# Down products in whole blocks and row-tile halves, and scores made for two heads at a time

## What was changed

The hidden rows are taken in another order. Of an expert's 336 rows, 256 fill two whole blocks; 64 more fill half a block, whose other half (64 partitions) belongs to its neighbour; the last 16 go with those of the seven other experts into one shared block, number 10. `down` now works on a pair of experts: two products on half the rows each, into banks 2 and 3, then two whole blocks for each expert. The shared block is scaled by the scores ahead of its product: `spread` (ScalarE) widens the scores, `share` (TensorE) transposes them, `lift` (VectorE) multiplies the activation by them, and its product is added to the sum as it is. Banks 2 and 3 serve `down` in every batch; before, bank 3 did so in batch 3 only. The ring of activations has 9 buffers in place of 6.

In batch 0 alone, `by_query`, `max_` and `score` work on two heads at a time, alternating between banks 4, 5 and banks 6, 7. The `ORDER` lists of all engines are written anew to fit; some semaphores are merged to make room.

```diff
-def first(e):
-
-    return e * I // P
-
-
-def last(e):
-
-    return (e * I + I - 1) // P
-
-
-def users(n):
-
-    return min(E8 - 1, (P * n + P - 1) // I)
-
-
-PIECE = [(e, n) for e in range(E8) for n in range(first(e), last(e) + 1)]
+SHARED = 10
+REST = 16
+
+
+def start_of(pair):
+
+    return 5 * pair + (pair > 1)
+
+
+def rows_of(n):
+
+    if n == SHARED:
+        return [e * I + I - REST + h for e in range(E8) for h in range(REST)]
+    pair, k = divmod(n - (n > SHARED), 5)
+    if k == 0:
+        return [(2 * pair + a) * I + 2 * P + h for a in range(2) for h in range(P // 2)]
+    return [(2 * pair + (k - 1) // 2) * I + (k - 1) % 2 * P + h for h in range(P)]
+
+
+PARTS, RING = 9, 9
+
+
+def expert_of(k):
+
+    return None if k == 4 else k - (k > 4)
+
+
+def final_part(n):
+
+    if n == SHARED:
+        return 4
+    pair, k = divmod(n - (n > SHARED), 5)
+    return 2 * pair + (pair > 1) + (k > 2)
+
+
...
-                dnb = sb("dnb", [P, len(PIECE) * D])
-                ld[name] = dnb[:, :].rearrange("p (a c) -> p a c", a=len(PIECE))
+                dnb = sb("dnb", [P, NB * D])
+                ld[name] = dnb[:, :].rearrange("p (a c) -> p a c", a=NB)
...
+        avb = sb("avb", [P, (RING - 6) * 256])
...
-        av = Sb[:, 1536:3072].rearrange("p (a c) -> p a c", a=6)
+        av = [Sb[:, 1536 + 256 * k:1792 + 256 * k] for k in range(6)] + [avb[:, 256 * k:256 * k + 256] for k in range(RING - 6)]
+        wide = sb("wide", [P, 2 * P])
...
-        def DOWN_BANK(b, e):
-            return 2 + e % 2 if b == 3 else 2
+        def DOWN_BANK(k):
+            e = expert_of(k)
+            return 2 if e is None else 2 + e % 2
+
+        SPLIT = (0,)
+
+        def shares(b):
+
+            return sum(8 if n in SPLIT else 4 for n in range(b))
 
...
-                act.wait_ge(sem("s2_psum"), g + 1)
+                act.wait_ge(sem("s2_psum"), shares(b) + (k if b in SPLIT else k // 2) + 1)
...
+            def spread(b, _):
+                act.wait_ge(sem("score_ready"), b + 1)
+                if b >= 1:
+                    act.wait_ge(sem("share_psum"), b)
+                act.activation(wide[:, :].rearrange("p (s r) -> p s r", r=REST), score[:, b % 2, :].unsqueeze(2).broadcast_to([P, 2 * E8, REST]),
+                               ACT.Copy).then_inc(sem("wide_ready"), 1)
 
...
-                if m >= 6:
-                    act.wait_ge(sem("y3_psum"), (m - 6) // NB * E8 + users((m - 6) % NB) + 1)
-                act.activation(av[:, m % 6, :], ps[:, GATE_BANK(m), 0:256], ACT.Silu).then_inc(sem("gate_ready"), 1)
+                if m >= RING:
+                    act.wait_ge(sem("y3_psum"), (m - RING) // NB * PARTS + final_part((m - RING) % NB) + 1)
+                act.activation(av[m % RING], ps[:, GATE_BANK(m), 0:256], ACT.Silu).then_inc(sem("gate_ready"), 1)
...
-            def max_(b, g):
-                v.wait_ge(sem("s1_psum"), b * 4 + g + 1)
-                v.tensor_reduce(mx[:, :, 4 * g:4 * g + 4].rearrange("p t r -> p r t"),
-                                ps[:, 4:8, :].rearrange("p r (t k) -> p r t k", t=2), AX, ALU.max)\
-                    .then_inc(sem("mx_ready"), 1)
+            def max_(b, i):
+                v.wait_ge(sem("s1_psum"), shares(b) + i + 1)
+                if b in SPLIT:
+                    g, h = divmod(i, 2)
+                    v.tensor_reduce(mx[:, :, 4 * g + 2 * h:4 * g + 2 * h + 2].rearrange("p t r -> p r t"),
+                                    ps[:, 4 + 2 * h:6 + 2 * h, :].rearrange("p r (t k) -> p r t k", t=2), AX, ALU.max)\
+                        .then_inc(sem("mx_ready"), 1)
+                else:
+                    v.tensor_reduce(mx[:, :, 4 * i:4 * i + 4].rearrange("p t r -> p r t"),
+                                    ps[:, 4:8, :].rearrange("p r (t k) -> p r t k", t=2), AX, ALU.max)\
+                        .then_inc(sem("mx_ready"), 1)
 
             def neg_max(b, _):
-                v.wait_ge(sem("mx_ready"), b * 4 + 4)
+                v.wait_ge(sem("mx_ready"), shares(b + 1))
                 v.tensor_scalar(qk[:, :, :, DK], mx[:, :, :], -1.0, None, ALU.mult).then_inc(sem("mrep_ready"), 1)
 
...
+            def lift(b, _):
+
+                m = b * NB + SHARED
+                v.wait_ge(sem("av_ready"), m + 1)
+                v.wait_ge(sem("share_psum"), b + 1)
+                v.tensor_tensor(av[m % RING], av[m % RING], ps[:, 2, 256:512], ALU.mult).then_inc(sem("lifted"), 1)
+
+            def gather(b, k):
+
+                e = expert_of(k)
+                v.wait_ge(sem("y3_psum"), b * PARTS + k + 1)
+                if k == 0 and b >= 1:
                     v.wait_ge(sem("x4_ready"), b)
+                y = ps[:, DOWN_BANK(k), 0:2 * D].rearrange("p (t d) -> p t d", t=2)
                 for t in range(2):
-                    y = ps[:, DOWN_BANK(b, e), t * D:t * D + D]
+                    if e is None:
+                        continue
                     w = score[:, b % 2, t * E8 + e:t * E8 + e + 1]
                     if e == 0:
-                        i = v.tensor_scalar(macc[:, t, :], y, w, None, ALU.mult)
+                        i = v.tensor_scalar(macc[:, t, :], y[:, t, :], w, None, ALU.mult)
                     else:
-                        i = v.scalar_tensor_tensor(macc[:, t, :], y, w, macc[:, t, :], ALU.mult, ALU.add)
+                        i = v.scalar_tensor_tensor(macc[:, t, :], y[:, t, :], w, macc[:, t, :], ALU.mult, ALU.add)
+                if e is None:
+                    i = v.tensor_tensor(macc[:, :, :], y, macc[:, :, :], ALU.add)
                 i.then_inc(sem("y3_used"), 1)
-                v.wait_ge(sem("y3_used"), b * E8 + e + 1)
+                v.wait_ge(sem("y3_used"), b * PARTS + k + 1)
 
...
-            def by_query(b, g):
-
-                if g == 0:
+            def by_query(b, i):
+
+                ahead = 2 if b in SPLIT else 1
+                if i < ahead:
                     pe.wait_ge(sem("QT_ready"), b + 1)
                 else:
-                    pe.wait_ge(sem("mx_ready"), b * 4 + g)
+                    pe.wait_ge(sem("mx_ready"), shares(b) + i - ahead + 1)
+                g, rows = (i // 2, range(i % 2 * 2, i % 2 * 2 + 2)) if b in SPLIT else (i, range(4))
                 for t in range(2):
-                    for r in range(4):
+                    for r in rows:
                         row = slice(HW * r, HW * r + HW)
-                        i = mm(ps[:, 4 + r, t * 256:t * 256 + 256], QT[row, g, t * P:t * P + P], KT[row, g, b * L:b * L + L])
-                i.then_inc(sem("s1_psum"), 1)
+                        n = mm(ps[:, 4 + r, t * 256:t * 256 + 256], QT[row, g, t * P:t * P + P], KT[row, g, b * L:b * L + L])
+                n.then_inc(sem("s1_psum"), 1)
 
...
-            def score_(b, g):
-
-                if g == 0:
+            def score_(b, i):
+
+                split = b in SPLIT
+                if i < (2 if split else 1):
                     pe.wait_ge(sem("mT_ready"), b + 1)
                 else:
-                    pe.wait_ge(sem("p_ready"), 8 * b + 2 * g)
+                    pe.wait_ge(sem("p_ready"), 8 * b + (i - 1 if split else 2 * i))
+                g, rows = (i // 2, range(i % 2 * 2, i % 2 * 2 + 2)) if split else (i, range(4))
                 for k in range(2):
-                    for r in range(4):
+                    for r in rows:
                         row = slice(HW * r, HW * r + HW)
-                        i = mm(ps[:, 4 + r, k * 256:k * 256 + 256], KT[row, g, b * L + k * P:b * L + k * P + P], QT[row, g, :])
-                i.then_inc(sem("s2_psum"), 1)
+                        n = mm(ps[:, 4 + r, k * 256:k * 256 + 256], KT[row, g, b * L + k * P:b * L + k * P + P], QT[row, g, :])
+                n.then_inc(sem("s2_psum"), 1)
 
...
-            def down(b, e):
-                m = b * E8 + e
-                pe.wait_ge(sem("av_ready"), b * NB + last(e) + 1)
-                bank = DOWN_BANK(b, e)
-                claim(bank, "y3_used", m + 1)
+            def share(b, _):
+
+                pe.wait_ge(sem("wide_ready"), b + 1)
+                claim(2, "lifted", b + 1)
                 for t in range(2):
-                    for n in range(first(e), last(e) + 1):
-                        i = mm(ps[:, bank, t * D:t * D + D], av[:, (b * NB + n) % 6, t * P:t * P + P],
-                               ld["dn"][:, PIECE.index((e, n)), :], n == first(e), n == last(e))
-                i.then_inc(sem("y3_psum"), 1)
+                    i = pe.transpose(ps[:, 2, 256 + t * P:256 + t * P + P], wide[:, t * P:t * P + P], ident[:, :])
+                i.then_inc(sem("share_psum"), 1)
+
+            def down(b, k):
+
+                if k == 2:
+                    pe.wait_ge(sem("lifted"), b + 1)
+                    claim(2, "y3_used", b * PARTS + 5)
+                    for t in range(2):
+                        i = mm(ps[:, 2, t * D:t * D + D], av[(b * NB + SHARED) % RING][:, t * P:t * P + P], ld["dn"][:, SHARED, :])
```

(106 more changed lines are left out.)

87 lines of the change are left out of this document (23 added, 64 removed).

## The program it belongs to

```
def _L1_xattn_ref(x, y, W_q, b_q, W_kv, b_kv, W_o, b_o, x_pos, y_pos):
    ...
    q = apply_rope(q, cos_q, sin_q)      # 16 heads of 8
    k = apply_rope(k, cos_k, sin_k)
    scores = jnp.einsum('bhqd,bhkd->bhqk', q, k) * scale
    attn = jax.nn.softmax(scores, axis=-1)
    out = jnp.einsum('bhqk,bhkd->bhqd', attn, v)
    ...
def _L1_ffn_ref(hidden_states, ...):
    probs = jax.nn.softmax(jnp.einsum('bsh,eh->bse', hidden_states, router_w), axis=-1)
    ...
    scores = jnp.where(mask, probs, 0.0)
    out = jnp.zeros_like(hidden_states)
    for e in range(E):                   # 8 experts
        g = jnp.einsum('bsh,ih->bsi', hidden_states, gate_w[e])   # i: 336
        u = jnp.einsum('bsh,ih->bsi', hidden_states, up_w[e])
        y = jnp.einsum('bsi,hi->bsh', jax.nn.silu(g) * u, down_w[e])
        out = out + scores[..., e:e + 1] * y
```

## Baseline

| | before |
|---|---|
| time, median of 3 runs | 401.76 us |
| time of the profiled execution | 395.57 us |
| its span | 393.8 us |
| mean granted TensorE clock | 0.948 |
| PE (TensorE matmul) busy | 362.4 us, 92% |
| DVE (VectorE) busy | 296.2 us, 75% |
| ACT (ScalarE) busy | 203.7 us, 52% |
| POOL (GpSimd) busy | 102.5 us, 26% |
| chain that ended last | PE 73%, DVE 18%, ACT 5%, issue 4% |

### Its profile

The page is one execution under the profiler, slowest core; times in us unless marked ns, Lnnn a source line. Parts: engine busy times, 40 slices in busy tenths (PEclk is TensorE's granted clock), DMA queues, the critical chain, the costliest instruction groups (busy, mean ns, idle before and its releaser), DMA issues.

```text
span 393.8 us, 8554 instructions
## 1 busy us (share of the span) xinstructions
PE 362.4 (92%) x3080; PEld 293.9 (75%) x3080; DVE 296.2 (75%) x1223; ACT 203.7 (52%) x411; POOL 102.5 (26%) x243
## 2 busy tenths in 40 slices
PE   8988889999965679699999999999999999999996
PEld 6967665578944467477787988787787876787995
DVE  6899789899998798789998879997227652345643
ACT  3563447720521047257786256668763679736421
POOL 5810203001630015426142783221326100020000
PEclk9999999985596669999999999999999999999999
DMA  7990000000032000000000000000000000000000
GB/s 239 334 347 2 2 2 3 0 2 2 0 103 86 2 0 4 0 2 2 1 2 2 2 0 2 2 13 2 2 2 0 2 17 0 2 2 13 2 0 14
DMA packets 6007, 11.95 MB, mean 30 GB/s; under 512 B 1869, under 2 KB 4429, under 8 KB 5454
## 3 DMA queue, kind: packets, MB, share of 16 engines
q1 hardware_dynamic: 5966, 11.41, 8.3%
HBM read 10.89 MB, written 0.52 MB: 29 GB/s over the span
## 4 chain that ended last, share of the span: by engine, by line
PE 73%; DVE 18%; ACT 5%; issue 4%; POOL 0%; DVEq 0%; POOLq 0%
PE ps L1266 69%; DVE mx L1172 2%; PE ps L1548 2%; DVE tix L1002 1%; DVE Y L1098 1%; DVE Xb L1108 1%; DVE top L995 1%; ACT probs L724 1%; ACT L625 1%; PE ps L1607 1%; ACT Sb L529 1%; DVE Xb L1085 1%; DVE xnb L1232 1%; DVE Gb L952 1%; DVE Sb L831 0%
## 5 line engine op out<-in xcount | busy, mean ns | idle before, releaser
L1266 PE MATMUL ps<-dnb,Sb 128*128 128x128 f32 x448 | 55.8, 277 | 0.2
L1266 PEld LDWEIGHTS ps<-dnb,Sb 128*128 128x128 f32 x448 | 53.6, 192 | 3.2 <-issue 1.1
L1266 PEld LDWEIGHTS ps<-Y,Xb 128*128 128x128 f16 x640 | 44.5, 166 | 9.8 <-issue 6.5
L625 ACT ACT_TABLE_LOAD x38 | 48.8, 1283 | 0.7
L1266 PE MATMUL ps<-Y,Xb 128*128 128x32 f16 (+1 forms) x640 | 46.9, 239 | 1.8 <-DVE Xb L1108 1.2
L767 ACT ACTIVATE Sb<-ps 128x256 f32<-128x256 f32 x84 | 31.1, 381 | 32.4 <-PE ps L1266 32.1
L529 ACT ACTIVATE Sb<-ps 128x256 f32<-128x256 f32 (+2 forms) x54 | 26.3, 493 | 37.4 <-PE ps L1266 20.4
L1266 PE MATMUL ps<-ctxTb,sb_guT 128*128 128x256 f32 x168 | 43.1, 388 | 0.7 <-DVE Sb L1242 0.6
L1232 DVE SCALAR_TENSOR_TENSOR xnb<-ps,score,xnb 128x128 f32<-128x128 f32 x56 | 17.0, 346 | 35.4 <-PE ps L1266 35.4
L1266 PE MATMUL ps<-Xb,sb_guT 128*128 128x256 f32 x168 | 41.6, 386 | 0.4 <-DVE Sb L1242 0.4
L1108 DVE TENSOR_TENSOR Xb<-elT,grid 128x2048 f16<-128x2048 f16 x32 | 39.4, 1239 | 1.6 <-PE ps L1266 1.2
(11 more groups left out here) (289 smaller groups left out, 660.1 us busy)
## 6 DMA issues: line engine op xcount, KB each, us to landing
sb_guT<-in_guT SPq DMA_DIRECT2D x1, 2688.0 KB
dnb<-in_dn SPq DMA_DIRECT2D x1, 1792.0 KB
simb<-in_w_q SPq DMA_DIRECT2D x1, 1024.0 KB, 6.5
simb<-in_w_qT SPq DMA_DIRECT2D x1, 1024.0 KB, 7.5
Gb<-in_dft SPq DMA_DIRECT2D x2, 256.0 KB, 3.2
Gb<-in_ctx SPq DMA_DIRECT2D x1, 512.0 KB, 3.6
sb_x<-in_x SPq DMA_DIRECT2D x1, 512.0 KB, 5.0
sb_downT<-in_downT SPq DMA_DIRECT2D x1, 512.0 KB, 9.6
```

Of the source, the lines that this page charges most:

```text
L625: act.activation(sm[:, 63:64], tg[:, 0:1], func).then_inc(sem("table_ready"), 1)
L1266: return pe.matmul(o, l, r, start=start, stop=stop)
```

## Timing with the edit

Slower: a run takes 4.1% more time than it did.

The changed kernel takes 413.07 us, the median of 4 runs (412.54 to 414.37). The kernel before took 400.18 us, the median of 4 runs (395.75 to 402.22), and the ratio is 1.0407 with a 95% interval of 1.0361 to 1.0454: 4% slower, where 389 us was forecast.

The account below looks back on a forecast made before the run. TensorE was taken as nearly never idle from about 178 us to the end, so work removed there comes off almost whole. Sum: 401.8 - 12 (down products) - 3 (score gaps) + 2 (waits) = 389 us; 383 to 396, 8 chances in 10.

Parts of the forecast that it names:

- the split gains 3 us: Batch 0's scores: with two pairs of banks, one fills while the other is reduced; four gaps of about 1.7 us, counted 3 us.
- 44 slots in place of 56, so 12.0 us less: Down products, per batch: if two halves run side by side, 12 fewer slots, times 4 batches times 0.249 us.
- The other case that the forecast named: Down products: were the halves serial, 52 slots a batch would save only 4.0 us.
- ahead of 178 us only batch 0's attention has TensorE waiting: Before 178 us, only the first batch's attention has TensorE waiting: 6.82 us busy of 10 between 128 and 138 us.
- The 2 us for new waits of TensorE: Given back: short VectorE and ScalarE instructions, and TensorE waits as each pair of experts claims banks 2 and 3; 2 us.
- a way to a slower kernel near 415 us: Each of 20 down steps stalls TensorE about a microsecond for bank 3, with serial halves: time ends near 415 us.

## Afterwards

### Why the prediction was wrong

The forecast was 389 us and faster; measured were 413.07 us, slower than before by a ratio of 1.0407. The largest part is the split of batch 0's scores into steps of two heads, which doubled TensorE's time for these products: it makes batch 0's attention 9.90 us longer of the 17.80 us that the profiled span grew (52.40 against 42.50 us). With the split alone added to the kernel before, the time rose from 397.73 to 405.26 us and that stretch to 50.02 us. With the split alone undone in the changed kernel the stretch was back at 45.25 us, though the kernel still took 411.18 us, as the stretch ahead of it, with the same program, took 133.42 us in that profile in place of 127.56. Second is the new order of the early steps: 4.75 us in this profile, and by itself it raised the time from 396.95 to 404.89 us, as much as the split did. Which of the two costs more in the median is therefore not settled. The down products, which were to give 12 us, took nothing off the time: the stretch of the expert layer is 3.15 us longer.

**The step that failed first: the split gains 3 us.** The forecast saw that VectorE's maxima and TensorE's products alternate, and counted the gaps that would close. They did close: in the pass of the maxima TensorE's idle time fell from 6.77 to 3.18 us. But the forecast left the price of the products themselves as it was, and did not ask what a step on two of the four row tiles (32 rows of the array each) costs. Standing alone, it costs as much as one on four: 8 instructions took 1.13 us where 16 take 1.15 us, both at 2.4 GHz. Only where a step on the other two tiles came right behind did the two run side by side. So the score products of batch 0 went from 6.62 to 10.41 us in the pass of the maxima, which ate what the overlap gained, and from 5.32 to 13.00 us in the pass that makes the scores again, where TensorE, not VectorE, ended last. There the granted clock also stayed at 1.2 GHz for most of the pass, and a step took 2.08 us. That the low clock goes with the idle tiles was shown by filling them with products that nobody reads: TensorE got more instructions, the mean clock of the stretch rose from 0.66 to 0.97, and the stretch fell from 52.40 to 42.93 us. Filled, the pass of the maxima was 15.12 us in place of 17.07 before, at a higher clock, and the other one 27.81 in place of 25.43, so the stretch as a whole gained nothing over the 42.50 us of before. The Trainium skill, in TensorE: Matmul & The Clock Gate, Part 1: The HAM clock gate, says that the throttled state is the default and that activity releases it. In this trace a TensorE shown as busy for 45.20 of 52.40 us was granted 0.66, and one busy for 37.88 of 42.93 us with its idle tiles filled was granted 0.97.

**The step that failed second: 44 slots in place of 56, so 12.0 us less.** The forecast priced two half products side by side as one whole one. The halves are shown starting together, as it assumed. What it left out is the passage between 64-row tiles and the full array. Around each group of halves four starts come 0.21 us apart where whole products come 0.11 us apart, about 0.4 us a group, and for 32 groups about 13 us, an estimate from one group. The down products' busy time so fell only from 55.82 to 52.20 us, of which new transposes took back 1.64 us. TensorE's busy time in the expert layer as a whole did not fall (212.26 to 212.91 us), and with more waiting that stretch grew from 218.86 to 222.01 us. With each half made on the full array, twice the array work, the down products were busy for 49.40 us and the stretch took 219.05 us. The Trainium skill states in TensorEngine Tiling (Array Packing), section Key Properties, that "Changing tiling mode (not just tile) drains the TensorE". The trace agrees: the four late starts lie around the two places where halves and whole products meet, and the weights of the first whole product behind the halves are loaded only from its own start, not 0.11 us ahead of it as between whole products. The other case that the forecast named, halves one after the other with 4.0 us to save, was too good as well: made so on the full array, they left TensorE's busy time in that stretch at 209.69 us, 2.57 us below the 212.26 of before.

**What was left out altogether: the early orders.** The forecast took the rewritten lists as a mere fit and gave them no price, as it held that ahead of 178 us only batch 0's attention has TensorE waiting. In fact TensorE was idle for 12.6 us of the 122.81 us before it. Set into the kernel before by themselves they raised its time from 396.95 to 404.89 us. Part of this is seen. Blocks of the product-key layer now run among the token steps, at 1.2 GHz, and take 2.1 us more for the same products; and 4.11 us of them lie in a stretch in which everything then waits for TensorE, where before VectorE ended last and none of them ran. Why the rest of the first stretch is later was not isolated. Its clock differs between executions of the same program, so 4.75 us is the figure of one profile; over all profiles the first stretch took 127.56 to 133.42 us with the new orders and 122.81 to 124.21 us with the old.

**What held.** The 2 us for new waits of TensorE were about right: in the expert layer its idle time is 222.01 - 212.91 = 9.1 us after and 218.86 - 212.26 = 6.6 us before. The expert layer is bound by TensorE in both. But nothing was there to be taken off. The forecast also named a way to a slower kernel near 415 us, by stalls for a shared bank with serial halves. That it gives about the measured time is chance: the added idle time is 2.5 us, not the 20 us of 20 stalls of a microsecond, and the loss lies in the split, the early orders and the passage between tile sizes.

### What to carry to other kernels

A row tile is cheap only while the others run beside it: price a step by the tiles that are active in it or right behind it, not by the mean of a group with all of them active. Each passage between 64-row tiles and the full array had a price of its own here, about 0.2 us, so a few half-row products between whole ones may cost more than the padding they save. Where a stage has run at the low clock, as batch 0's second score pass did here, a step that gets lighter for the array can get slower. And a new order of steps is a change like any other: ask which engine ends last in the stretch into which work is moved.

### What the runs showed of the hardware

- Adding products to idle row tiles made a stretch faster: 128 more instructions, 9.47 us less (52.40 to 42.93), at a mean granted clock of 0.97 in place of 0.66.
- Two steps on two row tiles each ran side by side when one came right behind the other: 16 instructions in 2.10 us, 8 alone in 2.08 us, both at 1.2 GHz.
- Two 64-row tiles start together, but a group of two such pairs between whole products delays what follows: starts at 406.01, 406.22, 406.43, 406.64, 406.85, and only then 0.11 us apart again.
- The low clock in the early stage differs between executions of one program: the first stretch, with the same program, took 127.56 us at a mean clock of 0.89 in one kernel and 133.42 us at 0.85 in another.
